# Attention with a channel mix, pipelined over head pairs: which of two groups of matmuls comes first in a step

### What is the reference?

```python
x = L0_attn_X                       # (32, 512, 256)
xn = _layernorm(x)
# attention: 16 heads of 16, causal
q, k, v = (einsum('hkd,bsd->bhsk', w, xn) for w in (q_w, k_w, v_w))
scores = where(causal, einsum('bhqk,bhsk->bhqs', q, k) * scale, -inf)
attn = einsum('hdv,bhsv->bsd', o_w, einsum('bhqs,bhsk->bhqk', softmax(scores), v))
# channel mix, with the token before
x_prev = concatenate([zeros, xn[:, :-1]], axis=1)
xr, xk = (mu * xn + (1 - mu) * x_prev for mu in (mu_r, mu_k))
ffn = sigmoid(xr @ W_r.T) * (square(relu(xk @ W_k.T)) @ W_v.T)
return x + attn + ffn
```

### Which lines change?

In each step TensorE issues the matmuls of `scores` for the next step ahead of those of `maxima` for this step. Waits, buffers and the queues of the other engines are as before.

```diff
                 for j in range(NS):
-                    maxima(b, j, parity)
                     if j + 1 < NS:
                         scores(b, j + 1, parity)
                     else:
                         scores(b + 1, 0, 1 - parity)
+                    maxima(b, j, parity)
                     for at, (_, end) in enumerate(LOTS):
                         if end - 1 + LAG == j:
                             lot(b, at, parity)
```

### What did one profiled run look like?

How to read it: one execution, slowest core, us unless ns; L and a number is a source line. 1 busy time by engine, 2 the same in 40 slices (tenths; PEclk the granted TensorE clock), 3 DMA queues, 4 the chain that set the end, 5 groups by cost and what they waited for, 6 DMA issues and landing times.

```text
span 1832.9 us, 39182 instructions
## 1 busy us (share of the span) xinstructions
PE 1715.6 (94%) x13568; PEld 1122.9 (61%) x13568; DVE 1406.4 (77%) x5195; ACT 1124.8 (61%) x1608; POOL 994.1 (54%) x1518
## 2 busy tenths in 40 slices
PE   4899999999999999999999999999999999999986
PEld 3556666666666666666666666666666666666644
DVE  4778788777888777887777878877878777788761
ACT  3466666666666666666666666666666666666642
POOL 6456555556555556545556655555655555655521
PEclk9899999999999999999999999999999999999986
DMA  4322233321233331233332223332123333123300
GB/s 132 83 53 53 71 93 94 94 78 48 68 89 94 93 90 49 63 79 94 94 94 59 60 71 94 93 94 72 48 69 94 94 93 85 49 67 82 82 13 24
DMA packets 68355, 139.70 MB, mean 76 GB/s; under 512 B 7744, under 2 KB 42688, under 8 KB 68160
## 3 DMA queue, kind: packets, MB, share of 16 engines
q1 hardware_dynamic: 65856, 136.15, 28.9%
q10 hardware_dynamic: 2304, 1.05, 0.2%
HBM read 18.61 MB, written 16.78 MB: 19 GB/s over the span
## 4 chain that ended last, share of the span: by engine, by line
PE 85%; DVE 8%; ACT 4%; POOL 1%; issue 1%; DMA 0%; POOLq 0%; ACTq 0%; DVEq 0%
PE bank L585 39%; PE attn L656 16%; PE top L617 13%; PE score L634 10%; DVE top L546 5%; ACT probs L452 4%; PE bank L699 3%; PE bank L681 2%; DVE split_b L482 1%; DVE split_a L478 1%; DVE maxes L546 1%; PE bank L714 1%; POOL rows L316 0%; DMA x_in<-x 0%; POOL q_stack L380 0%
## 5 line engine op out<-in xcount | busy, mean ns | idle before, releaser
L546 DVE CUSTOM_DVE_ANT_0 top<-top,causal 128x512 f32<-128x512 f32 (+3 forms) x2048 | 949.9, 521 | 370.6 <-PE top L617 368.4
L452 ACT ACTIVATE probs<-score 128x1024 f32<-128x1024 f32 x640 | 658.0, 1028 | 432.7 <-PE attn L656 266.9
L355 POOL TENSOR_SCALAR_AFFINE_SELECT probs<-probs 128x256 f32<-128x256 f32 (+1 forms) x896 | 415.2, 478 | 783.7 <-ACT probs L452 779.5
L617 PE MATMUL top<-k_stack,q_stack 63*128 63x512 f32 (+3 forms) x2048 | 358.9, 377 | 12.7 <-DVE maxes L546 7.1
L656 PE MATMUL attn<-probs,v_ones 128*17 128x512 f32 (+3 forms) x4096 | 355.1, 442 | 1.0 <-POOL probs L355 1.0
L634 PE MATMUL score<-q_stack,k_stack 64*128 64x512 f32 (+3 forms) x2048 | 287.8, 330 | 32.0 <-ACT probs L452 31.9
L617 PEld LDWEIGHTS top<-k_stack,q_stack 63*128 63x128 f32 x2048 | 181.6, 186 | 191.5 <-issue 93.5
L546 DVE DVE_READ_ACCUMULATOR2_ANT maxes<- 128x1 f32 x2048 | 289.4, 141 | 0.0
L634 PEld LDWEIGHTS score<-q_stack,k_stack 64*128 64x128 f32 x2048 | 181.3, 188 | 56.1 <-ACT probs L452 32.4
L656 PEld LDWEIGHTS attn<-probs,v_ones 128*17 128x17 f32 x4096 | 81.5, 96 | 137.0 <-issue 77.7
L585 PE MATMUL bank<-xs,w_q 128*128 128x512 f32 x384 | 109.6, 423 | 9.1 <-POOL xs L320 9.1
(11 more groups left out here) (77 smaller groups left out, 2053.3 us busy)
## 6 DMA issues: line engine op xcount, KB each, us to landing
q_stack<-split_a SPq DMA_DIRECT2D x192, 256.0 KB, 4.5
k_stack<-split_b SPq DMA_DIRECT2D x192, 256.0 KB, 6.2
x_in<-x SPq DMA_DIRECT2D x32, 512.0 KB, 3.7
out<-total SPq DMA_DIRECT2D x32, 512.0 KB, 2.9
q_stack<-shifts ACTq DMA_DIRECT2D x128, 8.0 KB
probs<-wq_t SPq DMA_DIRECT2D x1, 256.0 KB, 4.1
probs<-wk_t SPq DMA_DIRECT2D x1, 256.0 KB, 4.3
probs<-wv_t SPq DMA_DIRECT2D x1, 256.0 KB, 4.1
```

The source lines that it names most:

```text
L355: ins = nc.gpsimd.affine_select(out=view, in_=view, compare_op=ALU.is_ge, fill=0.0, base=0, pattern=[[0, view.shape[1]], [1, P]], channel_ ...
L452: nc.scalar.activation(probs[:, j % NPB, :, :], score[:, :, :], ACT.Exp).then_inc(exp_done, 1)
L546: ins = nc.vector.tensor_tensor_reduce(out=part, in0=part, in1=causal[:, SEQ - keys:SEQ], scale=1.0, scalar=LOWEST, op0=ALU.add, op1=ALU.m ...
L617: ins = nc.tensor.matmul(top[u][:, at:at + keys], qs[rows_of, at_pair, tile * P:(tile + 1) * P], ks[rows_of, at_pair, 0:keys], start=True, ...
```

### How long did it take before?

| | |
|---|---|
| time, median of 3 runs | 1827.24 us (1826.17 to 1830.78) |
| profiled execution | 1834.64 us, span 1832.9 us |
| granted TensorE clock, mean | 0.983 |
| TensorE (PE) busy | 1715.6 us, 94% |
| VectorE (DVE) busy | 1406.4 us, 77% |
| ScalarE (ACT) busy | 1124.8 us, 61% |
| GpSimd (POOL) busy | 994.1 us, 54% |
| chain that ended last | PE 85%, DVE 8%, ACT 4% |

### What happened to the run time?

New time over old: 1.0279, so slower.

The changed kernel takes 1879.09 us (median of 4 runs, 1877.17 to 1885.06), the kernel before 1828.97 us beside it (1826.17 to 1830.78). The ratio is 1.0279, 95% interval 1.0261 to 1.0298: slower by 50 us. The profiled execution's span is 1883.3 us against 1832.9, the mean granted clock 0.98 against 0.983.

The account below looks back on a forecast made before the run. TensorE was taken to bound the kernel, busy for 1715.6 of 1832.9 us, so added waits add time: 34 + 16 + 12 - 7 = 55 us on 1827, some absorbed by neighbouring waits, so 1880 us, range 1856 to 1898.

Parts of the forecast that it names:

- The cause that was named: TensorE: scores first reach the wait for ScalarE's exponential some 0.45 us earlier, and the maxima that hid it come behind.
- The term for the steps that already waited: TensorE's scores already waiting for the exponential: 76 waits, each 0.45 us longer with the maxima behind, 34 us more.
- The term for the near misses: Three or four of 20 steps, exponential hidden today: new waits of 0.14 to 0.23 us each, 16 us over 32 batches.
- The term for VectorE: VectorE gets its maxima about 0.4 us later, so TensorE's transpose waits longer for the split of q: 12 us more.
- The credit for TensorE's waits at the maxima: TensorE's own waits for VectorE at the maxima, 7.1 us, mostly go: 7 us taken off the sum.
- the other side: Exponentials waiting only for scores start 0.4 us earlier, waits for VectorE's maxima vanish: about 1818 us; faster by over 0.3%, 0.05.

### Why was the prediction right?

Foretold were 1880 us (1856 to 1898) and slower with a chance of 0.90; measured were 1879.09 us, 50 us more than before. The cause that was named is the cause; the sizes of its terms were partly off and made up for each other. Below, a batch has 20 steps, counted from 0, and a step lasts from the first of its matmuls of scores or maxima to that of the next step; step lengths are medians over the batches in mid-run, and there are 32 batches.

**The main cause, shown.** The exponential of the pair before must end before the scores may overwrite their tile. With the scores first, TensorE meets this wait sooner, and the maxima that ran during it come behind. In five of the 20 steps (4, 6, 9, 14 and 16) the exponential ends only after the step has begun; these steps, each taken with the one before it, grew by 1.06 us a batch, 34 of the 50 us. The waits of the scores for ScalarE went from 31.9 to 100.3 us. Each of these late exponentials started only when the lot in the step before had freed its buffer of probabilities. Steps 1, 11 and 19 are fed in the same way but are not late, as longer work stands behind the lot: in the changed kernel the exponential for step 11 ended at 940.88 us and the step began at 941.31. When a fifth buffer took the wait for the lot away, the two orders were 11.2 us apart (1775.49 and 1786.68 us) instead of 50. When only the 15 steps that meet no late exponential had the scores first, the kernel took 1837.88 us against 1830.05; when only the 5 others had them, it took 1884.68 us. The two costs, 7.8 and 54.6 us, come to more than the 50: where a step with the scores first is followed by one with the maxima first, these maxima run into VectorE, which is not yet done with the last ones.

**The term for the steps that already waited was too large.** Foretold were 76 waits times 0.45 us, 34 us. Here the number and the price were both off. Only two steps a batch, 9 and 16, already waited; 58 of the 76 waits, with 20.4 of the 31.9 us, lie between 130 and 1700 us, the others in the first and last batches. And the two steps cost 0.24 and 0.27 us, each with the step before it: 0.51 x 32 = 16.3 us. The failed step is the price of the maxima. It was taken as about 0.45 of the 0.5 us from their start to their end. But matmul groups overlap: behind the wait of step 9 the scores alone take 0.44 us to the start of the next work, scores and maxima together 0.67; in step 16 the scores alone take 0.44 us and both 0.71.

**The term for the near misses was right.** These are the steps whose exponential ends just after they begin and was hidden by the maxima. Foretold were 0.5 us a batch, 16 us. The pairs of steps 3+4, 5+6 and 13+14 grew by 0.20, 0.17 and 0.18 us: 0.55 x 32 = 17.6 us. The prediction read 0.19 us off the exponential that ended at 927.99 with the maxima at 927.85, which is step 14. The difference is 0.14; the other 0.05 us is the time from the end of an exponential to the scores that it holds, as in step 16 of the kernel before (932.97 to 933.02). In the changed kernel the wait of step 14 shows as 0.21 us.

**The term for VectorE was right in kind and somewhat large.** Foretold were 12 us for the transpose of the maxima in step 0, which waits until VectorE has split q behind the maxima. The failed size is VectorE's delay: taken as 0.4 us, measured as 0.23 (its maxima began 0.53 us into step 0 before and 0.76 after). The wait grew from 26.3 to 33.3 us. With the scores first in step 0 alone the step took 4.96 us instead of 4.73, 7.4 us in 32 batches, and the kernel 1836.00 us against 1830.05.

**The credit for TensorE's waits at the maxima was too large.** Foretold were up to 7 us back; these waits went from 7.1 to 3.2 us. In both kernels they lie in the first and last batches alone.

**What the sum left out.** Steps 1, 11 and others take 0.11 us a batch more, 3.5 us; the runs don't tell why. And in the profiled execution TensorE's clock fell three times in mid-run, which it did not do before: 4.5 us. So the parts are 16.3 + 17.6 + 7.7 + 3.5 + 4.5 = 49.6 of the 50.4 us by which the span grew. The 4.5 us belong to that execution, of 1885.06 us; the other three took 1877.17 to 1879.35 us at a mean clock of 0.985 or 0.986 instead of 0.980, and whether it fell in mid-run there is not known. The near agreement of 1880 with 1879.09 owes something to luck: a term twice too large stood in for costs that were not seen.

**Why it did not end on the other side.** That way was that the exponentials, given their scores 0.4 us sooner, run ahead and are there when TensorE comes. ScalarE did wait less for scores, 129.8 us instead of 156.9. But the exponentials that the five steps meet do not wait for scores but for the lot: from the start of the lot to the start of the scores of step 9 it is 2.29 us in either order.

### What carries over to other kernels?

Work that stands ahead of a wait in an engine's queue is its cover; before moving it, list for each step when the awaited instruction ends and when the engine would now ask for it, near misses included. Count the steps of one batch in mid-run, as totals over the whole run hold the waits of its start and end. Price the moved group by what it adds from start to start of its neighbours, since matmul groups overlap. A buffer's release often sets when the awaited instruction can start: here a fifth buffer gained 54 us where the order of the two groups was worth 50.

### What did the runs show of the hardware that was not expected?

**TensorE's clock fell behind a wait of 1.24 us, in three batches of some thirty.** In the profiled execution of the changed kernel the granted clock fell from 2.4 to 1.2 GHz three times in mid-run, at about 992, 1384 and 1777 us. Each time it fell just behind the wait of step 9 for the exponential, 1.24 us long. Timeline of the changed kernel, and the windows view of the same stretch (us, busy time and instructions of each engine, granted clock, DMA share, GB/s):

```profile
991.63 0.56 PE L634 MATMUL score<-q_stack,k_stack 64*128 64x512 f32 x2 [1.24 <-ACT probs L452]
...
992.55 2.93 PE L585 MATMUL bank<-w_fr,xs 128*128 128x256 f32 x12
```

```profile
990.00:992.00 2.00, 0.76 (x7) 0.38 (x5) 1.27 (x11) 1.53 (x2) 0.44 (x1) 0.98 0.00 0
992.00:994.00 2.00, 2.00 (x12) 1.78 (x9) 1.40 (x7) 1.03 (x2) 1.62 (x3) 0.50 0.00 0
994.00:996.00 2.00, 2.00 (x11) 1.48 (x10) 1.52 (x6) 0.48 (x1) 1.41 (x2) 0.66 0.00 0
996.00:998.00 2.00, 2.00 (x26) 1.29 (x25) 1.81 (x5) 1.42 (x3) 0.18 (x1) 1.00 0.04 8
```

The twelve matmuls with w_fr took 2.93 us instead of 1.68, and the step 3.78 instead of 2.28: 1.5 us each time, 4.5 us in all. The same wait stands in all the other mid-run batches of this kernel, where the clock did not fall, and in the kernel with the scores first in steps 4, 6, 9, 14 and 16 alone, which has no fall in mid-run. So the wait alone does not bring the fall, and what does was not tried. By the Trainium skill, page "TensorE: Matmul & The Clock Gate", section "Part 1: The HAM clock gate (the "warmup" mystery)", the throttled state is the default and activity lifts it. The rows agree in so far as the clock fell after TensorE had been busy for 0.76 of 2 us and came back under full work.

**A wait behind pipelined matmuls costs more than its row shows.** In the kernel before, step 16 shows 0.37 us of idle time for the exponential and step 9 shows 0.34; when the fifth buffer removed both waits, the two pairs of steps became 0.65 and 0.61 us shorter. The idle time is counted from the modelled end of the matmuls ahead, but undisturbed the scores would have started before that end. Step 17 of the kernel before has no such wait:

```profile
935.62 0.51 PE L617 MATMUL top<-k_stack,q_stack 63*128 63x384 f32 x4
935.97 0.45 PE L634 MATMUL score<-q_stack,k_stack 64*128 64x384 f32 x4
```

Here the scores start 0.35 us behind the maxima, in step 16 they start 1.00 us behind them (932.02 to 933.02), and the difference is 0.65 us.
